# Combination of expert rows, normalisation onto X and projection in one stage, by batches of five tiles

### Which function is being tuned?

```python
def _layernorm(x, axis=-1, eps=1e-05):
    m = jnp.mean(x, axis=axis, keepdims=True)
    v = jnp.var(x, axis=axis, keepdims=True)
    return (x - m) / jnp.sqrt(v + eps)
...
    # second layer: x here is _layernorm of the running x
        sel = jnp.take_along_axis(expert_out, topk_idx[:, :, :, None], axis=2)
        moe = jnp.sum(topk_w[..., None] * sel, axis=2)
        y = x + moe
        mu = jnp.mean(y, axis=-1, keepdims=True)
        var = jnp.var(y, axis=-1, keepdims=True)
        return (y - mu) / jnp.sqrt(var + EPS) * gamma + beta
...
    # third layer: x here is again _layernorm of the running x
            h = (x @ W).reshape(n, HEADS, C)
...
            a_src = jnp.einsum('nhc,hc->nh', h, att_src)
            a_dst = jnp.einsum('nhc,hc->nh', h, att_dst)
...
    x = x + _L0_gnn_ref(_layernorm(x, axis=-1), L0_gnn_W_self, L0_gnn_W_neigh, src, dst)
    x = x + _L0_ffn_ref(_layernorm(x, axis=-1)[None], L0_ffn_gate_w, L0_ffn_gate_b, L0_ffn_w1, L0_ffn_b1, L0_ffn_w2, L0_ffn_b2, L0_ffn_gamma, L0_ffn_beta)[0]
    x = x + _L1_gnn_ref(_layernorm(x, axis=-1), edge_index, L1_gnn_W, L1_gnn_att_src, L1_gnn_att_dst, L1_gnn_bias)
```

### What was edited?

The two stages become one, unrolled, in batches of five tiles (NORM). The normalised X is no longer computed again by VectorE but read from t_xn by DMA. The gathers take their indices straight from the tile of places and have six slots in place of three. Each batch has its own two statistics and roots. VectorE adds the expert rows, normalises onto X and takes statistics; ScalarE does the roots, the normalisation of X into the tile to be turned, the copy of the turned tile and the copies of the result; TensorE transposes and multiplies; SyncE loads and stores. VectorE takes one batch of additions ahead of the normalisation onto X, and the projection is one batch behind that. The addition of beta to X moves into the expert stage, one tile behind each of its first 24 tiles, and one more.

```diff
--- before.py
+++ after.py
@@ -617,13 +617,16 @@
         ffn0 = ctx.enter_context(ExitStack())
         mix = sb(ffn0, "mix", [P, 2 * NT])
         place = sb(ffn0, "place", [P, 2 * NT], I32)
-        W1 = sb(ffn0, "W1", [P, E0 * DC * F])
-        W2 = sb(ffn0, "W2", [P, E0 * FC * D])
-        s_w0 = sem(ffn0, "expert_weights")
         token = sb(ffn0, "token", [P, WT], I32)
         tile_e = sb(ffn0, "tile_e", [P, WT], I32)
         tile_hot = sb(ffn0, "tile_hot", [E0, WT])
         pairs = sb(ffn0, "pairs", [P, 1], I32)
+        gb0 = sb(ffn0, "gamma_beta0", [P, 2 * D])
+        s_gb = sem(ffn0, "gamma_beta")
+        weights0 = ctx.enter_context(ExitStack())
+        W1 = sb(weights0, "W1", [P, E0 * DC * F])
+        W2 = sb(weights0, "W2", [P, E0 * FC * D])
+        s_w0 = sem(weights0, "expert_weights")
         with ExitStack() as st, nc.Block() as block:
             TE = NT * E0
             kept = [sb(st, f"kept{s}", [P, D]) for s in range(2)]
@@ -947,6 +950,8 @@
             def _(sp):
                 sp.dma_start(B1[:], b1).then_inc(s_w, 16)
                 sp.dma_start(B2[:], b2).then_inc(s_w, 16)
+                sp.dma_start(gb0[:, 0:D], g0.partition_broadcast(P)).then_inc(s_gb, 16)
+                sp.dma_start(gb0[:, D:2 * D], be0.partition_broadcast(P)).then_inc(s_gb, 16)
 
                 def store(w, s, i):
                     sp.wait_ge(s_yr, w + 3)
@@ -1066,7 +1071,18 @@
                 stage(0, 0, 0)
                 stage(1, 1, 0)
                 m = tile_pairs(dve)
-                with dve.Fori(0, m) as i:
+                dve.wait_ge(s_gb, 32)
+
+                def add_beta(n):
+                    dve.tensor_tensor(X[:, cols(n, D)], X[:, cols(n, D)], gb0[:, D:2 * D], ALU.add)
+
+                with dve.Fori(0, NT // 2) as i:
+                    for j in (0, 1):
+                        stage(i * 2 + (2 + j), j, i + 1)
+                        take(i * 2 + j, j)
+                        add_beta(i * 2 + j)
+                add_beta(NT - 1)
+                with dve.Fori(NT // 2, m) as i:
                     for j in (0, 1):
                         stage(i * 2 + (2 + j), j, i + 1)
                         take(i * 2 + j, j)
@@ -1074,69 +1090,7 @@
                 take(m * 2 + 1, 1)
 
 
-        with ExitStack() as st, nc.Block() as block:
-            Y = [sb(st, f"Y{s}", [P, 2 * D]) for s in range(SLOTS3)]
-            gi = [sb(st, f"gi{s}", [P, 2], I32) for s in range(SLOTS3)]
-            mixed = sb(st, "mixed", [P, NT * D])
-            gb = sb(st, "gamma_beta0", [P, 2 * D])
-            tmp = [sb(st, f"tmp_mix{s}", [P, D]) for s in range(NORM)]
-            roots = root_sems(st)
-            s_nx = sem(st, "norm_step")
-            s_o = sem(st, "X_done")
-            s_gb = sem(st, "gamma_beta")
-            s_free = sem(st, "Y_free")
-            s_ix = sem(st, "idx_ready")
-            s_arr = [sem(st, f"Y_arrived{s}") for s in range(SLOTS3)]
-            s_dv = sem(st, "dve_done")
-
-            @block.sync
-            def _(sp):
-                sp.dma_start(gb[:, 0:D], g0.partition_broadcast(P)).then_inc(s_gb, 16)
-                sp.dma_start(gb[:, D:2 * D], be0.partition_broadcast(P)).then_inc(s_gb, 16)
-
-            @block.gpsimd
-            def _(pool):
-                def fetch(n, s, i):
-                    pool.wait_ge(s_free, n + 1)
-                    for j in range(2):
-                        pool.tensor_copy(gi[s][:, j:j + 1], place[:, bass.ds(n + j * NT, 1)]).then_inc(s_ix, 1)
-                    pool.wait_ge(s_ix, n * 2 + 2)
-                    hold(pool)
-                    for j in range(2):
-                        pool.indirect_dma_start(
-                            Y[s][:, j * D:(j + 1) * D], None, t_moe,
-                            bass.IndirectOffsetOnAxis(ap=gi[s][:, j:j + 1], axis=0)).then_inc(s_arr[s], 16)
-
-                ring(pool, 0, NT, fetch)
-
-            @block.vector
-            def _(dve):
-                dve.sem_inc(s_free, SLOTS3)
-                dve.wait_ge(s_gb, 32)
-
-                def mix_tile(n, s, i):
-
-                    done = Done(dve, s_dv, n * 4)
-                    yt = mixed[:, cols(n, D)]
-                    done(normalised(dve, yt, X, n))
-                    done(dve.tensor_tensor(X[:, cols(n, D)], X[:, cols(n, D)], gb[:, D:2 * D], ALU.add), wait=False)
-                    dve.wait_ge(s_arr[s], i * 32 + 32)
-                    done(dve.scalar_tensor_tensor(yt, Y[s][:, 0:D], mix[:, bass.ds(n, 1)], yt, ALU.mult, ALU.add))
-                    dve.scalar_tensor_tensor(yt, Y[s][:, D:2 * D], mix[:, bass.ds(n + NT, 1)], yt,
-                                             ALU.mult, ALU.add).then_inc(s_free, 1)
-                    dve.wait_ge(s_free, n + 1 + SLOTS3)
-                    dve.bn_stats(stats[:, cols(n, 6)], yt).then_inc(s_dv, 1)
-
-                ring(dve, 0, NT, mix_tile)
-                aggregate(dve, Done(dve, s_dv, 4 * NT), roots)
-
-                norm_onto_x(dve, s_nx, mixed, tmp, gb, s_o)
-
-            @block.scalar
-            def _(act):
-                take_roots(act, roots)
-
-        ffn0.close()
+        weights0.close()
 
         gat = ctx.enter_context(ExitStack())
         HL = sb(gat, "HL", [P, NT * MSG])
@@ -1146,14 +1100,42 @@
         slot_i = sb(gat, "slot_i", [P, 1 + NB32], I32)
         with ExitStack() as st, nc.Block() as block:
             WX = MSG + HEADS
+            NB = NT // NORM
+            SY = 3 * NORM
+            SN = 4
             W = sb(st, "W_l1", [P, DC * WX])
             att = sb(st, "att", [P, 2 * D])
             prod = sb(st, "prod", [P, D])
-            xn = [sb(st, f"xn_c{s}", [P, D]) for s in range(2)]
+            Y = [sb(st, f"Y{s}", [P, 2 * D]) for s in range(SLOTS6)]
+            y = [sb(st, f"mixed{s}", [P, D]) for s in range(SY)]
+            tmp = [sb(st, f"tmp_mix{s}", [P, D]) for s in range(NORM)]
+            xn = [sb(st, f"xn_c{s}", [P, D]) for s in range(SN)]
             xT = [sb(st, f"xT_c{s}", [P, D]) for s in range(2)]
+            stats_y = sb(st, "stats_y", [P, NT * 6])
+            mv_y = sb(st, "mv_y", [P, NT * 2])
+            rstd_y = sb(st, "rstd_y", [P, NT])
+            stats_x = sb(st, "stats_x", [P, NT * 6])
+            mv_x = sb(st, "mv_x", [P, NT * 2])
+            rstd_x = sb(st, "rstd_x", [P, NT])
+            shift_x = sb(st, "shift_x", [P, NT])
...
             s_hl = sem(st, "h_ready")
             s_st = sem(st, "stored")
             s_co = sem(st, "constants_ready")
-            roots = root_sems(st)
 
             @block.sync
             def _(sp):
+                def normed(n):
+                    if n >= SY:
+                        sp.wait_ge(s_tm, n - SY + 1)
+                    sp.dma_start(y[n % SY][:], t_xn[n * P:(n + 1) * P, :]).then_inc(s_yl[n // NORM % 3], 16)
+
+                for n in range(NORM):
+                    normed(n)
                 wv = W[:].rearrange("p (c n) -> p c n", c=DC)
                 sp.dma_start(wv[:, :, 0:D], gat_w.rearrange("(c p) n -> p c n", p=P)).then_inc(s_w, 16)
                 sp.dma_start(att[:, 0:D], att_src.rearrange("h c -> (h c)").partition_broadcast(P)).then_inc(s_w, 16)
                 sp.dma_start(att[:, D:2 * D], att_dst.rearrange("h c -> (h c)").partition_broadcast(P)).then_inc(s_w, 16)
-
-                def store(n, s, i):
+                for n in range(NORM, NT):
+                    normed(n)
+                for n in range(NT):
                     sp.wait_ge(s_hl, n + 1)
-                    sp.dma_start(t_gat[bass.ds(n * P, P), :], HL[:, cols(n, MSG)]).then_inc(s_st, 16)
-
-                tiles2(sp, NT, store)
+                    sp.dma_start(t_gat[n * P:(n + 1) * P, :], HL[:, cols(n, MSG)]).then_inc(s_st, 16)
                 sp.wait_ge(s_st, 16 * NT)
 
             @block.gpsimd
             def _(pool):
+                for n in range(NT):
+                    s = n % SLOTS6
+                    if n >= SLOTS6:
+                        pool.wait_ge(s_y2, n - SLOTS6 + 1)
+                    for j in range(2):
+                        pool.indirect_dma_start(
+                            Y[s][:, j * D:(j + 1) * D], None, t_moe,
+                            bass.IndirectOffsetOnAxis(ap=place[:, n + j * NT:n + j * NT + 1], axis=0)).then_inc(s_arr[s], 16)
+                for s in range(SLOTS6):
+                    pool.wait_ge(s_arr[s], 32 * ((NT - 1 - s) // SLOTS6 + 1))
                 done = Done(pool, s_co)
                 done(pool.memset(eye_slot[:], 0.0))
                 done(pool.memset(neg_head[:], 0.0))
@@ -1193,9 +1190,6 @@
             @block.vector
             def _(dve):
                 done = Done(dve, s_dv)
-                norm_stats(dve, done, X, roots)
-                for n in range(2):
-                    normalised(dve, xn[n][:], X, n).then_inc(s_xn, 1)
                 dve.wait_ge(s_w, 48)
                 for c in range(DC):
                     for j in range(2):
@@ -1204,48 +1198,143 @@
```

(178 more changed lines are left out.)

### Where does the old version spend its time?

One profiled execution on the slowest core, in us unless ns is written; L12 is line 12 of the kernel. 1 busy time (PEld: TensorE's weight loads), 2 busy tenths in 40 slices (PEclk: granted clock), 3 DMA queues, 4 the chain that ended last, 5 costly groups with the idle time before them and its releaser, 6 DMA issues. The chain is left out here.

```text
span 2157.3 us, 30299 instructions
## 1 busy us (share of the span) xinstructions
PE 1328.0 (62%) x6888; PEld 1093.1 (51%) x6889; DVE 1099.2 (51%) x3340; ACT 544.9 (25%) x1474; POOL 884.1 (41%) x1059
## 2 busy tenths in 40 slices
PE   1662565655653446999940066777777786019993
PEld 0222453444532434888840055666666675019993
DVE  4886212122124164333336865787778787862225
ACT  0110000000000134222210014565555554403441
POOL 0005777777772001222236127776767771000000
PEclk9876768677686556999975588999999998559997
DMA  3003333333332900111122035555555551010001
GB/s 84 24 29 89 105 105 105 105 105 105 105 105 77 344 27 26 58 58 58 58 60 79 22 114 151 158 157 149 151 149 153 152 156 48 0 49 0 0 0 59
DMA packets 102335, 193.08 MB, mean 90 GB/s; under 512 B 19454, under 2 KB 56313, under 8 KB 102174
## 3 DMA queue, kind: packets, MB, share of 16 engines
q0 software_dynamic: 42816, 117.78, 19.3%
q1 hardware_dynamic: 47038, 56.81, 8.2%
q10 hardware_dynamic: 12320, 16.78, 2.2%
HBM read 168.43 MB, written 22.85 MB: 89 GB/s over the span
## 5 line engine op out<-in xcount | busy, mean ns | idle before, releaser
L448 PE MATMUL banks<-G,S 128*128 128x257 f32 (+1 forms) x1568 | 488.2, 479 | 322.5 <-DMA G<-t_neigh,src_i 189.6
L448 PEld LDWEIGHTS banks<-G,S 128*128 128x128 f32 x1568 | 374.4, 245 | 426.5 <-issue 272.0
L420 POOL DMA_INDIRECT G<-t_neigh,src_i x392 | 372.7, 951 | 289.5 <-ACTq L460 170.3
L420 POOL DMA_INDIRECT G<-t_gat,src_i x392 | 372.7, 951 | 189.1 <-issue 112.1
L456 DVE SCALAR_TENSOR_TENSOR acc<-banks,turn_low,acc 128x257 f32 (+1 forms) x98 | 47.7, 487 | 372.7 <-PE banks L448 367.3
L167 ACT ACTIVATE rstd<-rstd 128x25 f32<-128x25 f32 x6 | 1.4, 225 | 692.9 <-DVE rstd L160 692.9
L2057 POOL COPY xin_g<-XN 128x256 f32 (+1 forms) x25 | 9.8, 395 | 300.8 <-PE banks L2074 164.5
L965 POOL COPY ti<-token 128x1 int32 x58 | 10.5, 182 | 286.6 <-DVE xT_f L1058 145.5
L1034 ACT ACTIVATE hT_f<-banks,B1T 128x128 f32<-128x128 f32 x232 | 72.5, 363 | 205.2 <-PE banks L985 205.2
L1418 ACT ACTIVATE S<-iota,dst_code 128x128 f32<-128x128 f32 x392 | 119.1, 386 | 0.4 <-issue 0.3
L985 PE MATMUL banks<-xT_f,w_of 128*128 128x128 f32 x928 | 116.5, 280 | 0.0
(11 more groups left out here) (336 smaller groups left out, 2198.9 us busy)
## 6 DMA issues: line engine op xcount, KB each, us to landing
W<-in_L_ffn_w ACTq DMA_DIRECT2D x2, 8192.0 KB, 38.7
srow<-t_slot SPq DMA_DIRECT2D x49, 256.0 KB, 4.2
drowb<-t_rel SPq DMA_DIRECT2D x49, 256.0 KB, 3.4
t_moe<-yout SPq DMA_DIRECT2D x58, 128.0 KB, 1.8
G<-t_neigh,src_i POOLq DMA_INDIRECT x392, 2.7
G<-t_gat,src_i POOLq DMA_INDIRECT x392
t_gat<-HL SPq DMA_DIRECT2D x25, 130.0 KB, 1.9
t_neigh<-HS SPq DMA_DIRECT2D x25, 128.0 KB, 1.7
```

Source lines behind the costliest of these rows:

```text
L420: pool.indirect_dma_start(into[s][:, k * pitch:k * pitch + width], None, table, bass.IndirectOffsetOnAxis(ap=src_i[:, g * GT + k:g * GT + ...
L448: mm = pe.matmul(bank[:, 0:width], S[:, k * P:(k + 1) * P], rows_[:, k * width:(k + 1) * width], start=(k == 0), stop=(k == GT - 1))
```

### How long did it take before?

| of the profiled execution | |
|---|---|
| its own time | 2159.51 us |
| span in the trace | 2157.3 us |
| mean granted TensorE clock | 0.801 |
| PE busy, share of the span | 1328.0 us, 62% |
| DVE busy | 1099.2 us, 51% |
| ACT busy | 544.9 us, 25% |
| POOL busy | 884.1 us, 41% |
| PE, DVE, ACT, POOL busy in 1150 to 1200 us | 0.00, 32.63, 0.23, 28.65 us |
| PE, DVE, ACT, POOL busy in 1200 to 1250 us | 10.63, 40.08, 3.20, 3.20 us |

### Faster or slower?

Faster: a run takes 3.0% less time than it did.

The changed kernel took 2092.66 us (median of 4 runs, 2088.81 to 2096.72) against 2157.89 us for the kernel before: ratio 0.9698, 95% interval 0.9677 to 0.9719, so 65 us or 3.0% less. Its profiled execution took 2092.3 us, with a span of 2090.6 us (2157.3 us before) and a mean granted clock of 0.811 (0.801 before).

What follows compares the result with a forecast made beforehand. VectorE was taken to pace the merged stage: about 18 us of start plus about 75 us ends near 1200 us, and the tail puts attention near 1219 us, 58 us earlier. Forecast 2100 us, between 2086 and 2119.

Steps and rivals of the forecast that it cites:

- The quicker gathers: Merged stage, GpSimd: without index copies, 50 gathers fall from about 85 us to about 62 us.
- Beta was free in the expert stage: Expert stage, which TensorE fills: the beta addition moved there was counted as costing no time.
- VectorE's end: Merged stage: about 18 us of weights and first gathers, then about 75 us of VectorE, ending near 1200 us.
- Its own terms for the second part: VectorE, each tile: four operations at 0.41 us, two statistics at 0.33 us; five batches' small operations and waits, 3 us each.
- the root queue in order: ScalarE, merged stage: one root queue in order, so the last batch's root stands behind the fourth projection.
- the tail: After VectorE's end: two projected batches of 10 to 13 us, 2 us store, stage change; attention starts near 1219 us.
- One duration: Projection on ScalarE: four operations a tile, each up to 0.37 us.
- The feared way to be slower: Merged stage: straight-line code for 25 tiles or four engines in lockstep outweighs the overlap, 2170 us; chance of slower 0.02.

### Why was the prediction right, and where it was off?

The forecast was 2100 us, between 2086 and 2119; measured were 2092.66 us, against 2157.89 us before.

**The main cause is the overlap.** The change took effect between the last expert tile and the attention stage, a stretch of 171.5 us before and 105.3 us after. With the same work on the same engines but gathering and adding, normalising and projecting one after another, the kernel took 2139.08 us and that stretch was 151.2 us: 45.9 us of the 66.2 us gained there are overlap. With only the projection held back the kernel took 2119.76 us and the stretch was 130.9 us, so 25.6 us come from projecting beside VectorE's work and 20.3 us from normalising while gathers still run.

**The quicker gathers are the second part.** The prediction said that without index copies the 50 gathers fall from about 85 to about 62 us; they fell from 83.8 to 64.9 us. Taking out only the copies in the kernel before, its gathers' loop unrolled, gave 2139.31 us and shortened the stretch by 17.5 us, to 154.0 us, after which VectorE's 2.56 us a tile was the limit. What they are worth depends on the rest: in the merged stage putting the copies back cost 10.7 us of the stretch (2103.59 us).

**Work moved off VectorE is worth little in series and much in the overlap.** In series, all of the change but the direct gathers (beta into the expert stage, the normalised rows by DMA, normalisation and copies to ScalarE, and smaller parts) shortened the stretch only from 154.0 to 151.2 us, and the whole times, 2139.31 and 2139.08 us, do not show it: VectorE's freed time went into waiting for gathers, 24.8 us in place of 0.7 us. In the merged stage, putting back only the second normalisation of X and beta, 17.5 us of VectorE, cost 13.3 us (2107.27 us). The Trainium skill says of such moves (Perfetto Trace Analysis, section "Optimizing Scalar/DVE Operations") that offloading VectorE's work to ScalarE may make sense if VectorE is saturated. The trace shows that condition, with VectorE busy 38.6 of 40.8 us in the middle of the merged stage. No run shows what the part that went to ScalarE was worth, for the work put back had gone to a DMA and to the expert stage.

**Beta was free in the expert stage**, as assumed: that stage took 256.5 us before and after.

**VectorE's end was met, in part by luck.** The prediction put about 18 us for the weights and the first gathers ahead of about 75 us for VectorE's operations, small steps and waits, and so had it end near 1200 us of the timeline. (Its own terms for the second part make 72.5 us.) The first took 16.0 us, 11.7 us of it a wait for the weights of the projection, and the second 79.5 us: two errors of opposite sign. VectorE finished the last statistics at 1196.9 us and, after 2.8 us of waiting for the root behind the fourth projected batch, its last operation at 1200.0 us. That wait, and one of 3.3 us before it behind the third batch, are the root queue in order that the prediction named; with the projection held back they were 0.3 us each.

**The step that was mis-sized is the tail.** The prediction put the attention stage near 1219 us, 19 us behind VectorE's end, and gave as its terms two projected batches of 10 to 13 us, a store of 2 us and the stage change. Both batches behind VectorE's end would already make 22 to 28 us without the stage change, so the 19 us hold only if a part of the fourth runs beside VectorE; how much, it did not say. The attention stage came at 1209.80 us, 9.8 us behind, and those 9.2 us are more than the 7.3 us by which the forecast was high. These are ScalarE's first and last operations of the third, fourth and fifth batch:

```profile
1180.22 1.09 ACT L1277 ACTIVATE xn_c<-X,shift_x,rstd_x 128x256 f32<-128x256 f32 x2
...
1189.48 0.38 ACT L1289 COPY HL<-banks 128x260 f32<-128x260 f32 x1
...
1190.42 1.09 ACT L1277 ACTIVATE xn_c<-X,shift_x,rstd_x 128x256 f32<-128x256 f32 x2 [0.45 <-DVE shift_x L1254]
...
1199.13 0.38 ACT L1289 COPY HL<-banks 128x260 f32<-128x260 f32 x1
...
1200.07 1.09 ACT L1277 ACTIVATE xn_c<-X,shift_x,rstd_x 128x256 f32<-128x256 f32 x2 [0.46 <-DVE shift_x L1254]
...
1207.10 0.38 ACT L1289 COPY HL<-banks 128x260 f32<-128x260 f32 x1
```

The last batch took 7.4 us (1200.07 to 1207.48) and the fourth 9.1 us (1190.42 to 1199.51). The fourth began before VectorE normalised the last batch, so it ran beside it; behind VectorE's end only the last batch and 2.3 us for store and stage change were left. In the last batch TensorE stayed at the upper of its two clock levels (granted clock 1.00, 1.06 us for a tile's matmuls). The first three, after idle times of 4.8 us and more, began at the lower one (granted clock 0.69 to 0.76 in their pieces, 2.12 or 2.13 us for the first tile) and took 9.4 to 9.8 us. For the first two of these that was off the path. The third and the fourth were on it, since their ends held up the two roots for which VectorE waited; had each taken 7.4 us, the stage would have been shorter by nearly 4 us, an estimate from these rows.

**One duration was too low.** ScalarE's operations were taken as up to 0.37 us each; the copies were about that or less (0.16 to 0.39 us), but the normalisation with scale and bias from a column took 0.60 us. The sum hardly moved: 0.60 + 0.38 + 0.38 + 0.16 = 1.52 us a tile, where four times 0.37 us is 1.48 us. The Trainium skill (ScalarE: Activation LUTs, section "What ACT_TABLE_LOAD costs") gives 186 ns and 0.833 ns an element, and about 93 ns more for each operand that is a column: 399 ns for 256 elements, 585 ns with two columns, estimates from that page. The trace agrees roughly, with 377 ns for the copy of 256 elements and 600 ns for the normalisation.

**The feared way to be slower did not come.** Straight-line code and four engines in step were to make the kernel slower, 2170 us; it became 65 us faster. The trace shows what the engines' waiting for each other cost VectorE in the merged stage: 7.2 us for gathers, 5.6 us of it in the second batch, and 6.0 us for the last two roots. Between 1139.0 and 1179.8 us it is idle 2.2 us in all.

### What carries over to other kernels?

When a chain of stages waits on a different engine in each, look for the overlap first: here the same work took 151.2 us in series and 105.3 us overlapped. Then relieve the engine that the overlap makes the limit. In series the relief of VectorE was worth 2.8 us, because VectorE waited for gathers with the time it saved; in the merged stage a part of the same relief was worth 13.3 us. So a change judged in series can be thrown away for the wrong reason. And check the next limit before adding more work to any side: gathers at 2.6 us a tile just kept up, at 3.0 us a tile they cost 10.7 us.

### What was not expected of the hardware?

- The wait between an index copy and its gather on GpSimd was 0.81 us a tile in a loop that also advanced a counter of its own, and 0.27 us in straight-line code with constant waits (20.2 and 6.9 us in 25 tiles). Which of the two differences made it so was not tried.
- GpSimd's column copies of 128 numbers took 259 ns on average beside the merged stage's work and 187 ns in the kernel before; gathers took 942 to 1279 ns in the merged stage and 942 to 1168 ns in the kernel before. What delays them was not tried.
- TensorE's clock fell inside a batch. The fourth batch began after 1.7 us of idle time at the upper level (granted clock 0.98 from 1191.0 to 1193.0 us, 1.26 us for the first tile's matmuls); then, with TensorE busy throughout, the granted clock was 0.50, the lower level, from 1193.0 to 1195.5 us (1.97 us for the second tile's), and 1.00 again from 1196.8 us. The last batch also began after 1.7 us of idle time and stayed at 1.00. Why the two differ these rows do not show.
